# Another order of the small steps of an expert pair: gate-weight turn, bias product, u product and z copy

### Which function is being tuned?

```python
u = xln0 + z @ Wout                                   # first attention's end
x = x + layernorm(u)
xln = layernorm(x)
logits = xln @ gate_w.T + gate_b                      # 10 gates, 8 real experts
w, selected = top_k(softmax(logits), 2)
combine_w = normalised weights of the real experts    # tokens x 8
expert_out = einsum('td,edh->teh', xln, expert_w) + expert_b
x = x + layernorm(einsum('te,teh->th', combine_w, expert_out))
```

### What does the change do?

On TensorE the gate-weight turn of a pair moves from the end of one body to the next one, behind the z turn; the bias product moves behind expert set 0; the u product moves ahead of the x turn. On ScalarE the gate-weight copy moves to the head of the body, which puts it behind the shifted norm (x1_norm) that ends the body before; then come the z copy, the first norm and the bias copy, in that order (before: bias copy, first norm, z copy). No work is added or removed.

```diff
@@ tensor, body(J, r)
             first = isinstance(J, int) and p == 0
             if on(J, r, 0):
+                pe.wait_ge(weights_ready, p + 1)
+                for t in range(2):
+                    ins = pe.transpose(m.psum[0:EXPERTS, GATE_BANK, (1 + t) * P:(2 + t) * P], weights[:, par, t, :],
+                                       m.ident[:, :])
+                ins.then_inc(wt_full, 1)
+            if on(J, r, 0) and not first:
+                experts(p, par, range(0, 1))
+            if on(J, r, 0):
 
                 pe.wait_ge(wt_ready, p + 1)
                 pe.wait_ge(low_ready, p + 1)
...
                 ins.then_inc(bias_full, 1)
-            if on(J, r, 0) and not first:
-                experts(p, par, range(0, 1))
+            if on(J, r, 2):
+                product_u(p, par)
             if on(J, r, 1):
                 pe.wait_ge(xln_ready, p + 2)
                 ge(pe, bias_ready, p + 1)
                 turn(XT_BANK, xln[nxt]).then_inc(xt_full, 1)
-            if on(J, r, 2):
-                product_u(p, par)
...
                 experts(p, par, range(3, SETS))
-            if on(J, r, 1):
-                pe.wait_ge(weights_ready, p + 2)
-                for t in range(2):
-                    ins = pe.transpose(... weights[:, nxt, t, :] ...)
-                ins.then_inc(wt_full, 1)
@@ scalar, body(J, r)
             if on(J, r, 0):
+                act.wait_ge(wt_full, p + 1)
+                ge(act, bias_full, p - 1)
+                act.copy(wt[:, par, :, :].rearrange("e t q -> e (t q)"),
+                         m.psum[0:EXPERTS, GATE_BANK, P:3 * P]).then_inc(wt_ready, 1)
+            if on(J, r, 2):
+                copy_zt(p, par)
+                first_norm(p)
+            if on(J, r, 0):
                 act.wait_ge(bias_full, p + 1)
                 ge(act, added, 4 * SETS * (p - 1))
                 act.copy(flat(y_bias[par]), m.psum[:, XT_BANK, :]).then_inc(bias_ready, 1)
-            if on(J, r, 2):
-                first_norm(p)
-            if on(J, r, 2):
-                copy_zt(p, par)
...
-            first = isinstance(J, int) and p == -1
-            if first:
-                x1_norm(p, par)
-            if on(J, r, 1):
-                act.wait_ge(wt_full, p + 2)
-                ge(act, bias_full, p)
-                act.copy(wt[:, nxt, ...], m.psum[0:EXPERTS, GATE_BANK, P:3 * P]).then_inc(wt_ready, 1)
-            if on(J, r, 2) and not first:
+            if on(J, r, 2):
                 x1_norm(p, par)
```

More of the change, by code:

```diff
@@ L1164, in body @@
                 experts(p, par, range(3, SETS))
-            if on(J, r, 1):
-                pe.wait_ge(weights_ready, p + 2)
-                for t in range(2):
-                    ins = pe.transpose(m.psum[0:EXPERTS, GATE_BANK, (1 + t) * P:(2 + t) * P], weights[:, nxt, t, :],
-                                       m.ident[:, :])
-                ins.then_inc(wt_full, 1)
         if part == "turn":
@@ L1242, in body @@
                 u_norm(p)
-            first = isinstance(J, int) and p == -1
-            if first:
-                x1_norm(p, par)
-            if on(J, r, 1):
-                act.wait_ge(wt_full, p + 2)
-                ge(act, bias_full, p)
-                act.copy(wt[:, nxt, :, :].rearrange("e t q -> e (t q)"),
-                         m.psum[0:EXPERTS, GATE_BANK, P:3 * P]).then_inc(wt_ready, 1)
-            if on(J, r, 2) and not first:
+            if on(J, r, 2):
                 x1_norm(p, par)
```

### Where does the old version spend its time?

How to read it: one execution, slowest core, us unless ns; L and a number is a source line. 1 busy time by engine, 2 the same in 40 slices (tenths; PEclk the granted TensorE clock), 3 DMA queues, 4 the chain that set the end, 5 groups by cost and what they waited for, 6 DMA issues and landing times. The chain is left out here.

```text
span 2006.7 us, 36878 instructions
## 1 busy us (share of the span) xinstructions
PE 1929.4 (96%) x10576; PEld 883.1 (44%) x10576; DVE 1602.1 (80%) x2356; ACT 1280.8 (64%) x2470; POOL 406.0 (20%) x781
## 2 busy tenths in 40 slices
PE   7989999999999999889999898999999999999997
PEld 4643333333333333367777553333333333333344
DVE  5388999989999988167777647899999999999834
ACT  2327777777787777733333232778777777777763
POOL 1100000000000000134443200000255065235413
PEclk9969999999999999889999895999999999999999
DMA  7631211221111121000000053112112211112102
GB/s 263 197 95 35 42 33 34 39 52 34 35 39 34 34 53 33 1 1 1 0 0 0 24 152 68 35 35 41 34 34 52 38 34 41 33 34 46 14 2 84
DMA packets 82938, 93.27 MB, mean 46 GB/s; under 512 B 38960, under 2 KB 51898, under 8 KB 82874
## 3 DMA queue, kind: packets, MB, share of 16 engines
q1 hardware_dynamic: 81920, 91.70, 19.5%
q10 hardware_dynamic: 960, 0.85, 0.1%
HBM read 60.49 MB, written 32.01 MB: 46 GB/s over the span
## 5 line engine op out<-in xcount | busy, mean ns | idle before, releaser
L878 ACT ACTIVATE scratch<-psum 128x512 f32<-128x512 f32 x2048 | 1067.0, 604 | 370.1 <-PE psum L810 369.3
L919 DVE TENSOR_REDUCE minus_max<-psum 128x1 f32<-128x1024 f32 x1024 | 1205.9, 1219 | 119.7 <-PE psum L758 119.5
L810 PE MATMUL psum<-q_stack,k_stack 50*128 50x512 f32 x2048 | 802.7, 466 | 3.4 <-ACT scratch L878 0.5
L758 PE MATMUL psum<-k_stack,q_stack 48*128 48x512 f32 x2048 | 698.2, 454 | 13.5 <-DVE minus_max L919 6.9
L784 PE MATMUL psum<-scratch,v_group 128*32 128x512 f32 x4096 | 549.7, 609 | 7.2 <-ACT scratch L863 2.0
L758 PEld LDWEIGHTS psum<-k_stack,q_stack 48*128 48x128 f32 x2048 | 321.6, 192 | 525.8 <-DVE minus_max L919 484.0
L810 PEld LDWEIGHTS psum<-q_stack,k_stack 50*128 50x128 f32 x2048 | 335.9, 185 | 189.6 <-ACT scratch L878 156.7
L725 POOL TENSOR_TENSOR max_parts<-turned,zeros 128x32 fp32r<-128x32 f32 x64 | 16.1, 252 | 875.2 <-DVE turned L925 875.2
L784 PEld LDWEIGHTS psum<-scratch,v_group 128*32 128x32 f32 x4096 | 82.6, 108 | 140.8 <-issue 72.3
L1330 DVE SCALAR_TENSOR_TENSOR scratch<-psum,v_res,scratch 128x256 f32<-128x256 f32 x256 | 108.7, 477 | 26.3 <-PE psum L1100 10.8
L1098 PE MATMUL psum<-k_stack,x_pieces 128*128 128x512 f32 x256 | 107.3, 419 | 1.5 <-DVE x_pieces L1338 1.5
(11 more groups left out here) (143 smaller groups left out, 1378.8 us busy)
## 6 DMA issues: line engine op xcount, KB each, us to landing
q_stack<-q_parts SPq DMA_DIRECT2D x384, 64.0 KB, 2.2
k_stack<-k_parts SPq DMA_DIRECT2D x192, 128.0 KB, 4.2
q_parts<-scratch SPq DMA_DIRECT2D x16, 1024.0 KB, 4.2
k_parts<-scratch SPq DMA_DIRECT2D x8, 1024.0 KB, 4.4
x_res<-in_x SPq DMA_DIRECT2D x8, 512.0 KB, 6.8
q_stack<-max_parts SPq DMA_DIRECT2D x256, 4.0 KB
out<-x_res SPq DMA_DIRECT2D x8, 512.0 KB, 3.0
expert_w_sb<-in_expert_w SPq DMA_DIRECT2D x2, 1024.0 KB
```

Source lines behind the costliest of these rows:

```text
L758: ins = pe.matmul(m.psum[:, S_BANK + 2 * slot + kh, :], m.q_stack[rows, half_r % 4, pair, t * P:(t + 1) * P], m.k_stack[rows, half_r // 2 ...
L810: pe.matmul(m.psum[:, bank, :], m.k_stack[rows, r // 2 % 2, h // 2, s * P:(s + 1) * P], m.q_stack[rows, r % 4, h // 2, :], start=True, sto ...
L878: act.activation(probs[s % P_SLOTS][:, h, :], m.psum[:, st_ring(r, i)[0], :], ACT.Exp, scale=SCALE).then_inc(exp_done, 1)
L919: dve.tensor_reduce(m.minus_max[:, par, unit:unit + 1], banks, AX.XY, ALU.max, negate=True).then_inc(item_done, 1)
```

### How fast was the old version?

| | |
|---|---|
| time, median of 3 | 2010.48 us (2008.59 to 2010.48) |
| profiled execution, its own time | 2008.53 us |
| its span | 2006.7 us |
| PE, DVE, ACT, POOL busy in 900 to 950 us | 48.50, 39.02, 18.23, 19.68 us of 50 |
| the same in 1000 to 1050 us | 48.63, 39.08, 19.39, 21.04 us of 50 |
| gate-weight turns, first and last in the trace (15 of 16 pairs) | 878.1 and 1115.6 us |
| expert set 0 of one pair, first product to x turn | 966.58 to 969.45 us |
| u product to set 1, set 1 to gate product, gate product to set 2 | 970.24, 971.89, 974.84, 975.64 us |
| first norm (2 x 128x256), z copy, ScalarE | 1.09 us at 968.63, 0.56 us at 969.63 |
| second set-2 add, VectorE | waits 0.26 us for PE, starts at 978.69 |

### What was expected?

TensorE is busy nearly all of the experts' loop, but waits on VectorE, GpSimd and ScalarE close it. Pair growth of likeliest 0.2 us times 14 gave about +3, from 2010.5 to 2013.5 us, 8 times in 10 between 2005 and 2020.

### Did it help?

Change in run time: -0.33%.

The changed kernel takes 2000.55 us (median of 14 runs, 1998.88 to 2006.08); the kernel before took 2008.98 us beside it (14 runs, 2001.82 to 2011.92). The ratio is 0.9967, with a 95% interval of 0.9955 to 0.9979: some 6.6 us faster. The profiled execution took 1999.99 us, its span is 1998.2 us.

What follows compares the result with a forecast made beforehand.

Steps and rivals of the forecast that it cites:

- the sum of the pair: Experts' loop: TensorE's gain eaten, VectorE a little later, so each pair grows by 0.1 to 0.4 us, likeliest 0.2.
- TensorE's gain: TensorE in each pair: gate-turn bubble and u product's wait removed, but eaten, with the gate product at 10.45 us against 10.46.
- What closes the pair: Experts' loop: closed by waits for gate weights from VectorE, the shifted norm from GpSimd and ScalarE, and VectorE's adds.
- The bubble at the gate turn: TensorE ahead of the gate-weight turn: 0.29 us of idle time, removed because the z turn now covers it.
- The new wait: TensorE before the bias product: gate-weight copy done at 4.15 us, bias product starts at 4.2, some 0.8 us of waiting.
- The gate product's place: TensorE: bias 1.05, u product 1.65, x turn 0.6 and set 1 2.95 put the gate product at 10.45 us.
- VectorE's delay: VectorE: adds of set 0 begin 0.85 us later, at 6.45, end at 8.35; the u add starts 0.4 later.
- The edges: Experts' loop: 14 like pairs of 16.96 us, gate turns at 878.1 to 1115.6 us; the growth was taken times 14.
- The other side: GpSimd and shifted norm earlier, gate copy in time: 7.5 us gained, giving 2003; faster by over 0.2% given 0.22.

### Why was the prediction wrong?

The forecast was 2013.5 us, 3 us slower; the measured time is 2000.55 us and the ratio 0.9967. In the traces the mixture became 4.3 us shorter. The main cause is on ScalarE: the z copy no longer stands behind the bias copy and the first norm, so the u product no longer waits for it. With that move alone, put into the kernel before, the ten like pairs fell from 17.09 to 16.60 us each and the kernel to 0.9941 of its time (0.9924 to 0.9957). The full change keeps only 0.19 us of a pair (16.90), because it also puts the gate-weight copy behind the shifted norm. With that copy back ahead of the norm, the pair took 16.50 us and the kernel 0.9930 (0.9910 to 0.9949). In times: 2009.94 us before, 1997.23 with the z copy alone ahead, 1993.73 with all of the change but the late gate-weight copy, 2000.55 with all of it. What the bias product behind set 0, the u product ahead of the x turn and the bias copy behind the first norm give one by one was not run; with the moved gate turn they are the step from 16.60 to 16.50 us.

The step that failed is the sum of the pair, in two terms. It had VectorE late by 0.4 us at the u add, because the adds of set 0 begin later; the u add came as early as before (8.01 us behind the gate weights, before 8.03). And it had TensorE's gain eaten at the gate product, which came 0.18 us sooner (10.34 instead of 10.52).

Point by point:

- **What closes the pair: half seen.** The prediction named the waits but summed them as gains of TensorE (0.29 us before the gate turn, 0.20 to 0.39 before the u product), to be eaten by a new wait. The loop runs gate weights, statistics, GpSimd, shifted norm, what ScalarE does next, u product, set 1, gate product, set 2, adds, gate weights. What ScalarE puts between shifted norm and u product is paid in each pair. Before, that was bias copy, first norm and z copy, and the u product started 5.92 us behind the gate weights. Now it is the gate-weight copy and then the bias product on TensorE, and the u product starts at 5.31 (964.25 - 958.94). The x turn, which stood ahead of the u product, now stands behind it, so the gate product gains less than this 0.61.
- **The bubble at the gate turn: rightly kept small in effect, but listed as removed gain.** With the gate turn alone behind the z turn, the pair stayed at 17.08 us (ratio 0.9989, 0.9971 to 1.0006). Its 0.29 us came back as a wait of 0.45 us for the gate-weight copy, before the bias product.
- **The new wait: right.** The prediction had the bias product at 4.2 us behind the gate turn with a wait of 0.8. The bias product started 4.05 us behind it and 4.25 behind the gate weights. The waits of the like pairs are 0.77 to 0.90 us, and 1.10 in one. With the gate-weight copy back ahead of the shifted norm they are gone, and the pair is 0.40 us shorter.
- **The gate product's place: mis-sized.** The sum gave 10.45 us behind the gate turn, no gain against 10.46. It took 0.6 us for the x turn and 2.95 for set 1, 3.55 together. From x turn to gate product are 3.20 us (969.28 - 966.08), since the 0.60 is a modelled end that overlaps the next start. The other way, it took 1.65 us for the u product, and from its start to the x turn are 1.83 (966.08 - 964.25). Counted from the gate weights, the gate product comes at 10.34, and before the change at 10.52.
- **VectorE's delay: the step that turned the sign.** The adds of set 0 were to begin at 6.45 us behind the gate turn; they began at 6.43 behind the gate weights, 6.23 behind the gate turn. They were to take 1.9 and end at 8.35, making the u add 0.4 late. That 1.89 held a gap of 0.23, as the adds had begun at 969.02, before set 0 was through at 969.45. With the set long done they ran back to back in 1.66, and the u add came at 8.01, just as before (972.35 - 964.32 = 8.03). From the u add to the gate weights it then took 8.97 us instead of 9.12, for VectorE's wait for TensorE at its second set-2 add (0.26 us before) became shorter by that much: its four set-2 adds still took 1.86 us, where four back to back take 1.66, so TensorE still comes last there, 0.18 us sooner than before. So this pair shrank by 0.17 us and the mean by 0.19, where 0.2 of growth was forecast.
- **The edges: left out.** The sum was one pair times 14, with 16.96 us as the mean pair. The trace has 16 gate turns, the first at 861.9 us and not at 878.1; of the 14 intervals counted as alike, the first is 18.0 and the last 14.7 us, and ten alike take 17.09. The first pairs are 4.1 us faster. Before, waits for the bias copy (0.77 us), for z (0.74, ahead of a u product at half speed, 3.42 us) and for the gate weights (1.97) stood there, and with the z copy alone ahead this part is 2.0 us shorter than in the mean of the two traces of the kernel before. By the estimate from the granted clock (0.83 and 0.80 before, 0.86 after, from 840 to 900 us) 2.7 us of the 4.1 go with the clock; what made it rise was not separated. Between gate products 13 and 16 the change gives back 2.2. About 1.7 of these go to a half-speed stretch: the pair that has it takes 18.65 us, its neighbours 16.96. The rest is a pair with no u product, where bias product and x turn wait 0.66 and 0.77 us.
- **The other side, 2003 us for a gate copy in time: near in number, wrong in reason.** This case wanted GpSimd and the shifted norm to come earlier, so that the gate copy is in time. The norm started 2.65 us behind the gate turn instead of 2.78 (2.85 behind the gate weights, as before), and the gate copy was never in time. With that copy put ahead of the norm, the kernel took 1993.73 us, so the case was also priced too low: 7.5 us against 16 by the medians.

On the gaps the Trainium skill says, in "Perfetto Trace Analysis", Optimization Strategy, to find the gaps on the engine to be sped up and which semaphore ends them, and then to make those dependencies come sooner. For the wait for z the traces agree, at 0.49 us a pair. For the gap of 0.29 us before the gate turn they do not: closing it alone gave nothing, as the pair of 17.08 us shows.

In the changed kernel's second trace the clock is at half speed at one u product (3.50 us instead of 1.99), behind a pair like its neighbours, with a wait of 0.89 us before the bias product. The Trainium skill, "TensorE: Matmul & The Clock Gate", Part 1, has the array at 1.2 GHz when it was idle and at 2.4 GHz once busy. The start of the mixture agrees: TensorE was idle 4.7 and 1.2 us ahead of it, and the first u product took 3.7 us. The late drop does not come behind such an idle time, as the longest wait in the like pairs is 1.1 us. It is seen in the three traces in which the bias product waits some 0.8 us a pair, and in none of the five others. One of these five, with the gate turn alone moved, waits 0.45 us before the bias product and 0.23 to 0.61 before the u product in every like pair and holds its clock. So which wait sets the drop off is not shown.

What stays open: by the medians the kernel gained 8.4 us, by the ratio 6.6, by two traces each 7.8, and the mixture accounts for 4.3. The other 3.5 lie where both kernels run the same instructions: 0.9 us ahead of the mixture, 2.6 behind it. Behind the mixture, traces of other kernels have 865.4 to 867.9 us; the kernel before has 868.8 and 871.3. The kernel with only the gate turn moved, which starts that part at 1135.96 us, near the kernel before (1135.42), has 865.44. The start of that part is therefore not the reason, and 4.8 us of products put into the changed kernel took none of that part of the gain away. A good part of it goes with the clock: at an equal mean granted clock of 0.971 the two kernels differ by 5.2 us, near the mixture's 4.3, and 35 of 42 executions of the kernel before have a clock below 0.970, of the changed one 2 of 20. Whether the change itself keeps the clock up outside the mixture was not settled.

### What carries over to other kernels?

In a software pipeline, follow the dependence once round, from one pair's value to the next pair's same value. Here only the waits on that ring were worth their length (0.49 us a pair for z, 0.40 for the gate-weight copy); the bubble on the busiest engine beside it moved a few instructions on. Behind a late arrival on a lightly loaded engine (here ScalarE, busy 39% of the ten like pairs, behind the shifted norm), put first what the busiest engine waits for, and do ahead of the arrival what does not need it. For a sum, use start-to-start times: a group's duration can hold gaps that vanish, or a modelled end that overlaps.

### What did the runs show of the hardware?

I had not expected the clock to drop in the middle of a stretch in which TensorE is over 95% busy (161.81 of 170 us from 890 to 1060 us). In all three traces with the wait of some 0.8 us before the bias product the granted clock in 1060 to 1110 us is 0.97, and it is 1.00 in the five others (two of the kernel before, three of kernels without that wait). One such stretch cost 1.7 us. I had also not expected the same code behind the mixture to take from 865.4 to 871.3 us between traces; in the longest, the granted clock in 1200 to 1300 us is 0.74 instead of 0.80. Nor had I expected the mean granted clock of an execution to tell so much of its time: in the kernel before, 2010.0 us in the mean of 13 executions at 0.967 and 2005.4 in the mean of three at 0.971.
